# A routed expert layer with tiles taken from both ends of the list, scales from ScalarE's queue and seven x slots

### What is the reference?

```python
def reference(x, cond, weights, gate_w, gate_bias, fc1_w, fc2_w, w1, w2, shared_up_w, shared_down_w):
    h = jnp.einsum('bct,bcd->bdt', x, weights[cond]).reshape(-1, 256)      # (4096, 256)
    scores = jax.nn.sigmoid(h @ gate_w.T)                                  # 32 experts, 4 groups of 8
    # the 2 best groups of a token, then its 8 best experts in them
    wsel = wsel / wsel.sum(-1, keepdims=True) * 2.5
    cw = zeros((T, 32)).at[token, topi].add(wsel)
    x_lat = h @ fc1_w.T                                                    # (4096, 128)
    a = relu2(jnp.einsum('tl,eil->eti', x_lat, w1)) * cw.T[:, :, None]
    routed = jnp.einsum('eti,eli->tl', a, w2) @ fc2_w.T
    shared = relu2(h @ shared_up_w.T) @ shared_down_w.T
    return x + (shared + routed).reshape(x.shape)
```

### What does the change do?

x slots go from 5 to 7; loads of raw weights, their rounding on ScalarE and VectorE and their stores move ahead; `w_stored` and `s_stored` become several semaphores. The tile table lists the tiles as 0, 18, 1, 17, ... The scales are transposed and copied three tiles ahead on TensorE and ScalarE, and stored from ScalarE's queue into a ring of four. In the scatter GpSimd waits, before every four issues, until all earlier ones have landed. The loads of scale rows (`sid`) are parted from those of the rows.

```diff
...
 SHARED_UNITS = BLOCKS * 2
-X_RING = 5
+X_RING = 7
 XC_RING = 4
 SID_RING = 8
+S_RING = 4
...
     w_dram = nc.dram_tensor("w_dram", (GROUPS, P, PAIRS, 2, 2, 2 * P), f32).ap()
-    s_dram = nc.dram_tensor("s_dram", (3, GROUP_SIZE, BANK), f32).ap()
+    s_dram = nc.dram_tensor("s_dram", (S_RING, GROUP_SIZE, BANK), f32).ap()
...
         shared_stored = sems("shared_stored", X_RING)
-        w_stored = sem("w_stored")
+        w_stored = [sems(f"w_stored{slot}_", 2) for slot in range(2)]
         dummy_stored = sem("dummy_stored")
...
         w_loaded = [sems(f"w_loaded{slot}_", PAIRS) for slot in range(2)]
-        s_stored = sem("s_stored")
+        s_stored = sems("s_stored", S_RING)
         scale_loaded = sems("scale_loaded", PAIRS)
...
             load_x(0)
-            load_raw(0)
             half = B // 2
...
                     sp.dma_start(raw_down, down_w).then_inc(down_loaded, DMA)
-            for b in range(2, X_RING):
-                load_x(b)
+            load_x(2)
+            load_raw(0)
+            load_x(3)
             sp.dma_start(bias_sb[:, :], gate_b.rearrange("(a e) -> a e", a=1).to_broadcast([P, EXPERTS]))\
...
+            for b in range(4, X_RING):
+                load_x(b)
...
                     sp.wait_ge(w_lo, 2 * g + w + 1)
-                    sp.dma_start(w_dram[g, :, :, w], w_ring[:, g % 2, :, w].bitcast(f32)).then_inc(w_stored, DMA)
+                    sp.dma_start(w_dram[g, :, :, w], w_ring[:, g % 2, :, w].bitcast(f32)).then_inc(w_stored[g % 2][w], DMA)
...
             store_shared(1)
-            next_x(1)
             store_split(1)
...
             store_shared(2)
-            next_x(2)
             store_shared(3)
+            store_split(2)
+            load_raw(3)
...
+            def load_sid(i):
                 if i >= SID_RING:
...
-            def store_s(i):
-                sp.wait_ge(s_t_copied, i + 1)
-                sp.dma_start(s_dram[i % 3], s_t[0:GROUP_SIZE, i % 2, :]).then_inc(s_stored, DMA)
...
                     sp.wait_ge(scaled_ready, PAIRS * (i - 1) + u + 1)
-                src = s_dram[i % 3, 2 * u:2 * u + 2, :].rearrange("e t -> (e t)").rearrange("(a n) -> a n", a=1)
+                if u == 0:
+                    sp.wait_ge(s_stored[i % S_RING], (i // S_RING + 1) * DMA)
+                src = s_dram[i % S_RING, 2 * u:2 * u + 2, :].rearrange("e t -> (e t)").rearrange("(a n) -> a n", a=1)
                 sp.dma_start(scale_ring[:, u, :], src.to_broadcast([P, UNIT])).then_inc(scale_loaded[u], DMA)
             store_shared(4)
+            store_split(3)
             sp.wait_ge(table_ready, 1)
...
                 sp.dma_start(rows_dram[bass.ds(pad, BANK), :], pad_rows).then_inc(pads_stored, DMA)
-            store_split(2)
-            load_raw(3)
-            store_shared(5)
-            for i in range(3):
+            for i in range(4):
                 read_table(i)
...
                 read_group(i)
-            store_split(3)
-            sp.wait_ge(w_stored, 2 * GROUPS * DMA)
+            for slot in range(2):
+                for w in range(2):
+                    sp.wait_ge(w_stored[slot][w], GROUPS // 2 * DMA)
             for u in range(PAIRS):
...
                     load_weights(i, u)
-            store_shared(6)
+            store_shared(5)
             sp.wait_ge(pads_stored, GROUPS * DMA)
...
             for i in range(2):
+                load_sid(i)
                 load_rows(i)
+            for i in range(2, 4):
+                load_sid(i)
+            store_shared(6)
             store_shared(7)
-            store_s(0)
-            sp.wait_ge(s_stored, DMA)
+            load_rows(2)
             for u in range(PAIRS):
                 load_scale(0, u)
-            load_rows(2)
             for i in range(X_TILES):
-                more = i + 1 < X_TILES
-                if more:
-                    store_s(i + 1)
-                    sp.wait_ge(s_stored, (i + 2) * DMA)
-                    load_scale(i + 1, 0)
-                    if i > 0:
-                        read_group(i + 1)
-                        load_weights(i + 1, 0)
-                    load_scale(i + 1, 1)
-                    if i > 0:
-                        load_weights(i + 1, 1)
-                if i + 3 < X_TILES:
-                    read_table(i + 3)
-                if more:
-                    load_scale(i + 1, 2)
-                    if i > 0:
-                        load_weights(i + 1, 2)
-                if i + 3 < X_TILES:
-                    load_rows(i + 3)
-                if more:
-                    load_scale(i + 1, 3)
-                    if i > 0:
-                        load_weights(i + 1, 3)
+                for u in range(PAIRS):
+                    if u == 3 and i + 4 < X_TILES:
+                        read_table(i + 4)
+                        load_sid(i + 4)
+                    if u == 3 and i + 3 < X_TILES:
+                        load_rows(i + 3)
+                    if i + 1 < X_TILES:
+                        if u == 0 and i > 0:
+                            read_group(i + 1)
+                        load_scale(i + 1, u)
+                        if i > 0:
+                            load_weights(i + 1, u)
             sp.wait_ge(out_added, X_TILES * BT * DMA)
...
                 for n in range(NB):
+                    if n % 2 == 0:
...
+                        if k + n > 0:
+                            pool.wait_ge(rows_scattered, (k * NB + n) * TOP_GROUPS * DMA)
                     for which in range(TOP_GROUPS):
...
                 else:
-                    pe.wait_ge(s_t_copied, i + 1)
+                    pe.wait_ge(s_t_copied, min(i + 2, X_TILES))
                 for j in range(BT):
...
                 pe.wait_ge(sid_loaded[i % SID_RING], (i // SID_RING + 1) * DMA)
-                pe.wait_ge(x_hi_ready, max(1, i))
-                pe.wait_ge(x_lo_ready, max(1, i))
-                if i == 1:
-                    pe.wait_ge(s_t_copied, 1)
...
+                pe.wait_ge(x_hi_ready, max(1, i - 1))
+                pe.wait_ge(x_lo_ready, max(1, i - 1))
+                if 0 < i < 3:
+                    pe.wait_ge(s_t_copied, i)
                 for j in range(BT):
...
             transpose_x(0)
-            transpose_s(0)
-            transpose_s(1)
+            for i in range(3):
+                transpose_s(i)
             experts_up(0, 0)
...
                         fc2(i - 1, u // 2)
-                    if u == 2 and i + 2 < X_TILES:
-                        transpose_s(i + 2)
+                    if u == 2 and i + 3 < X_TILES:
+                        transpose_s(i + 3)
             for part in range(2):
...
                     if g >= 2:
-                        act.wait_ge(w_stored, (2 * (g - 2) + w + 1) * DMA)
+                        act.wait_ge(w_stored[g % 2][w], DMA)
                     act.activation(w_ring[:, g % 2, :, w, 0, :], raw_experts[:, w, :].rearrange("q (u c) -> q u c", u=PAIRS), ACT.Copy).then_inc(w_hi, 1)
...
                 if i >= 2:
-                    act.wait_ge(s_stored, (i - 1) * DMA)
+                    act.wait_ge(s_stored[(i - 2) % S_RING], ((i - 2) // S_RING + 1) * DMA)
                 act.activation(s_t[0:GROUP_SIZE, i % 2, :], t_banks[0:GROUP_SIZE, 0, :], ACT.Copy).then_inc(s_t_copied, 1)
...
+            def store_s(i):
...
+                act.wait_ge(s_t_copied, i + 1)
+                act.dma_start(s_dram[i % S_RING], s_t[0:GROUP_SIZE, i % 2, :]).then_inc(s_stored[i % S_RING], DMA)
...
             round_projection(3)
-            root_of_weights(0)
             latent_and_scores(2)
             latent_and_scores(3)
+            root_of_weights(0)
             relu_shared(2)
...
             round_projection(5)
-            root_of_weights(1)
+            round_weights(1)
             latent_and_scores(4)
             latent_and_scores(5)
+            root_of_weights(1)
             relu_shared(4)
...
             square_shared(5)
-            round_weights(1)
             relu_shared(6)
...
             latent_and_scores(6)
+            round_weights(2)
             latent_and_scores(7)
...
                     root_of_weights(3)
-                if u in (11, 13):
-                    round_weights({11: 2, 13: 3}[u])
+                if u == 9:
+                    round_weights(3)
             round_x(0)
-            copy_s(0)
-            copy_s(1)
+            for i in range(3):
+                copy_s(i)
+                store_s(i)
             square(0, 0)
...
                 square(i, 3)
-                if i + 2 < X_TILES:
-                    copy_s(i + 2)
+                if i + 3 < X_TILES:
+                    copy_s(i + 3)
                 if i + 1 < X_TILES:
                     square(i + 1, 0)
+                if i + 3 < X_TILES:
+                    store_s(i + 3)
                 if i > 0:
...
                     if g >= 2:
-                        dve.wait_ge(w_stored, (2 * (g - 2) + w + 1) * DMA)
```

(10 more changed lines are left out.)

### What did one profiled run look like?

How to read it: one execution, slowest core, us unless ns; L and a number is a source line. 1 busy time by engine, 2 the same in 40 slices (tenths; PEclk the granted TensorE clock), 3 DMA queues, 4 the chain that set the end, 5 groups by cost and what they waited for, 6 DMA issues and landing times.

```text
span 553.4 us, 7101 instructions
## 1 busy us (share of the span) xinstructions
PE 447.5 (81%) x2340; PEld 379.2 (69%) x2340; DVE 309.6 (56%) x494; ACT 283.9 (51%) x343; POOL 199.1 (36%) x158
## 2 busy tenths in 40 slices
PE   7697988972986976227999997999969898999970
PEld 7587878852976955215788875888848776888850
DVE  2258354372453814014877774777747765777830
ACT  3263241361343525013777773777746765777730
POOL 4000741720172470000044543445334443454654
PEclk9799667877896997756999998999989999999985
DMA  6981212136030293867678899988999899898643
GB/s 195 252 324 56 82 36 83 63 120 213 8 105 25 81 309 143 301 227 223 218 202 215 217 279 323 235 217 220 305 274 239 228 289 320 212 233 215 147 57 39
DMA packets 69974, 104.20 MB, mean 188 GB/s; under 512 B 20425, under 2 KB 49610, under 8 KB 69346
## 3 DMA queue, kind: packets, MB, share of 16 engines
q1 hardware_dynamic: 55778, 87.88, 48.2%
q0 software_dynamic: 14160, 15.87, 17.5%
HBM read 98.04 MB, written 30.96 MB: 233 GB/s over the span
## 4 chain that ended last, share of the span: by engine, by line
PE 52%; DMA 21%; issue 9%; SPq 5%; DVE 4%; POOL 3%; ACT 3%; another core or an unknown queue 1%; POOLq 0%; DVEq 0%; ACTq 0%
PE h_banks L637 14%; PE y_banks L658 12%; PE y_banks L597 5%; PE h_banks L579 5%; PE t_banks L541 5%; DMA w_ring<-w_dram 4%; POOL out_x L488 3%; DMA out_x<-res,sid_sb 3%; PE t_banks L676 3%; DMA s_dram<-s_t 3%; PE h_banks L519 3%; DMA res<-in_experts_raw 2%; DMA rows_sb<-rows_dram 2%; DMA out_x<-x_in 2%; PE t_banks L622 2%
## 5 line engine op out<-in xcount | busy, mean ns | idle before, releaser
L488 POOL DMA_INDIRECT out_x<-res,sid_sb x76 | 125.9, 1657 | 213.2 <-DMA out_x<-res,sid_sb 97.8
L931 DVE TENSOR_TENSOR act_lo<-act_full,act_hi 128x1024 fp32r<-128x1024 f32 x92 | 112.5, 1223 | 41.4 <-ACT act_full L791 20.5
L1142 DVE SCALAR_TENSOR_TENSOR scaled<-h_banks,cond_bd 128x1024 f32<-128x1024 f32 x76 | 93.0, 1223 | 72.3 <-PE h_banks L637 59.7
L637 PE MATMUL h_banks<-xc_hi,w_ring 128*128 128x512 f32 x304 | 103.3, 422 | 20.1 <-DMA w_ring<-w_dram 15.1
L467 POOL DMA_INDIRECT rows_dram<-payload,slot_idx x64 | 66.3, 1036 | 110.9 <-DVE payload L1065 92.6
L812 ACT ACTIVATE act_hi<-scaled 128x1024 fp32r<-128x1024 f32 x76 | 79.9, 1052 | 7.3 <-DVE scaled L1142 6.4
L658 PE MATMUL y_banks<-act_hi,w_ring 128*128 128x512 f32 x304 | 83.0, 395 | 0.0
L814 ACT ACTIVATE act_full<-scaled 128x1024 f32<-128x1024 f32 x76 | 79.8, 1049 | 0.0
L637 PEld LDWEIGHTS h_banks<-xc_hi,w_ring 128*128 128x128 f32 x304 | 54.1, 197 | 33.0 <-issue 21.9
L658 PEld LDWEIGHTS y_banks<-act_hi,w_ring 128*128 128x128 f32 x304 | 58.1, 192 | 13.0 <-ACT act_hi L812 0.3
L637 PE MATMUL h_banks<-xc_lo,w_ring 128*128 128x512 f32 x152 | 61.5, 405 | 0.0
(11 more groups left out here) (131 smaller groups left out, 711.2 us busy)
## 6 DMA issues: line engine op xcount, KB each, us to landing
w_ring<-w_dram SPq DMA_DIRECT2D x76, 512.0 KB
cond_bd<-s_dram SPq DMA_DIRECT2D x76, 512.0 KB
w_dram<-w_ring SPq DMA_DIRECT2D x8, 1024.0 KB
rows_sb<-rows_dram SPq DMA_DIRECT2D x19, 256.0 KB
x_in<-in_x SPq DMA_DIRECT2D x8, 512.0 KB, 5.2
res<-in_experts_raw SPq DMA_DIRECT2D x4, 1024.0 KB
out_x<-x_in SPq DMA_DIRECT2D x8, 512.0 KB, 3.0
rows_dram<-in_pad_rows SPq DMA_DIRECT2D x5, 328.0 KB, 4.9
```

What stands on the lines that cost most here:

```text
L488: pool.indirect_dma_start(out, bass.IndirectOffsetOnAxis(ap=sid_sb[:, i % SID_RING, j, GROUP_SIZE:PER_GROUP], axis=0), res[:, i % 2, j * H ...
L637: last = pe.matmul(h_banks[:, s, m * BANK:(m + 1) * BANK], w, v, start=n == 0, stop=n == 2)
L931: dve.tensor_tensor(act_lo[:, s, :], act_full[:, s, :], act_hi[:, s, :].bitcast(f32), ALU.subtract).then_inc(act_lo_ready, 1)
L1142: dve.scalar_tensor_tensor(scaled[:, u % 2, :], h_banks[:, slot_of["e", n], :], 0.0, scale_ring[:, u, :], ALU.max, ALU.mult).then_inc(scal ...
```

### What were the times without the change?

| what | value |
|---|---|
| median of 3 (lowest to highest) | 553.85 us (550.33 to 556.03) |
| profiled execution, its span | 555.17 us, 553.4 us |
| busy: PE, DVE, ACT, POOL | 447.5 us (81%), 309.6 us, 283.9 us, 199.1 us |
| chain that ended last: PE, DMA, issue, SyncE's queue | 52%, 21%, 9%, 5% |
| from 100 us on, PE waited for rows_sb / w_ring / x_in loads | 19.0 us once / 15.1 us in 7 / 9.8 us once |
| DMA share and PE busy, 323 to 337 us | 0.96, 10.02 us of 14 |
| DMA share and PE busy, 395 to 413 us | 1.02, 12.78 us of 18 |
| DMA share and PE busy, 443 to 471 us | 1.02, 23.81 us of 28 |
| DMA share and PE busy, 493 to 530 us | 0.73, 36.64 us of 37 |
| last scatter-add on GpSimd issued at | 546.24 us |

### What was predicted before the run?

TensorE was longest but stopped for transfers up to about 244 us; expert-stage group changes lost 26 us to reloads at a DMA share near 1. 553.85 - 27 - 20 = 507, rounded to 506 us; range 490 to 526.

### What happened to the run time?

The kernel now needs 9.0% less time.

| what | before | after |
|---|---|---|
| median (runs) | 554.22 us (10) | 503.11 us (10) |
| ratio, 95% interval | | 0.9101 (0.9061 to 0.914) |
| span of the profiled execution | 553.4 us | 501.2 us |
| first transposes of the experts on TensorE | 243.33 us | 211.92 us |
| last scatter-add issued on GpSimd | 546.24 us | 494.01 us |

In both stages TensorE runs the same matmuls (about 1048 and 1292 records), so a part of either gain is matmuls that ran at a higher clock.

A forecast was written before the change was run, and what follows sets the result against it.

The forecast's parts named there:

- 27 us saved ahead of the experts: Before the expert stage: row load and transposes start the experts near 217 us instead of 244, saving 27 us.
- 20 in their stage: Expert stage: of 26 us lost where the group changes, 20 us are saved by fewer reloads and scales off the chain.
- The scatter waits: Last scatter batch on GpSimd: three waits at 4 us each, so 34 us instead of 21.9, done near 207 to 210.
- The removed stops for x and for raw weights: TensorE's chain before the experts: seven x slots remove a 13.1 us stop, the earlier split a 12.88 us one.
- the waits of the earlier batches have room before the next batch's data: Scatter batches before the last: their added waits fit in before the next batch's data, so they delay nothing.
- The rows' load after the scatters: Before the experts: with splits stored earlier, the last scatters decide the row load; experts then start near 217 us.
- The reloads: Expert stage, group changes: taking tiles from both ends cuts six weight reloads to about two or three.
- The slower side: Scatter waits over 8 us each, rows late by 35 us, tiles near 15 us: about 562 us; chance of slower 0.05.

### Why was the prediction right?

The forecast was 506 us, with 27 us saved ahead of the experts and 20 in their stage. Measured were 503.11 us, and in the traces 31.4 and 20.8 us. Total and both parts came out. The reasons for the first part did not, and that its 27 us came near the 31.4 is in part luck: stops priced too high stood in for a gain that was not in the sum.

- **The scatter waits were taken as a cost; they are the largest gain.** I reckoned with a last batch of 34 us instead of 21.9, and it measured 32.4, but took nothing for what scatters in a row do to the other engines. With the waits alone added, the kernel before fell from 554.95 to 529.78 us and its experts began 26.4 us sooner; with the waits alone removed, the changed kernel rose from 503.11 to 518.68 us and its experts began 17.4 us later. This is the main cause of what was gained ahead of the experts, and, by the waits added alone, half of the whole 51 us. Near the end of sixteen scatters in a row TensorE and SyncE step slowly, matmuls 0.7 us apart instead of 0.12, at a DMA share of 18%, and ScalarE and VectorE stand in waits that nothing in the profile ends. The step that failed read the waits only on the engine that waits.
- **TensorE's clock was not in the sum.** After such a stretch the granted clock fell from 1.00 to 0.50 for 13 us. With the waits alone added TensorE was busy for 161.2 us ahead of the experts instead of 177.8, for the same matmuls, at a mean clock of 0.87 instead of 0.82: 16.6 of the 26.4 us, of which the clock's own part is not separated. In the expert stage it is 6.9 of the 20.8 us (269.8 to 262.9 us busy); the rest is fewer stops.
- **The removed stops for x and for raw weights were priced at their length.** 13.1 and 12.9 us stood in the chain, and I let both go. The last batch of scatters was to start 14 us sooner, near 173 us, because the stop for x was gone. It started at 173.58, but for another reason: with seven slots and early splits and no waits it started at 187.79, no sooner than the 186.76 before. Put back singly into the changed kernel, five x slots cost 5.7 us and the late splits 7.1; beside the kernel before with the waits added, the changed kernel, which has slots and splits as well, starts its experts only 5.0 us sooner (216.89 to 211.92). That much of each stop hides behind the last scatters is the likely reason. The claim that the waits of the earlier batches have room before the next batch's data was wrong as well: the payload of the last batch was written at 166.05 us, and its scatters began at 173.58, behind the batch before.
- **The rows' load after the scatters was right.** I put the end of the last batch at 207 to 210 us; the last issue ended at 205.98, and the load took 3.4 us instead of 11.0.
- **The reloads were right in number, and only half the cause.** I expected six to become two or three; 8.39 MB less were moved, four times 2 MB. The order of the tiles alone took the kernel before from 556.48 to 535.35 us. But with the tiles back in the list's order the changed kernel stayed at 503.10 us while moving all 104.20 MB at up to 341 GB/s. At a change of group the kernel before stopped because SyncE waited for its store of the scales (6.38 us for 16 KB) and ordered the next scales and weights behind it; the changed kernel has that wait once in the stage, not 18 times. Either half of the change takes the stop away: the order alone 16.7 us of the stage, the rest without the order 20.8, both 20.8. The store was not moved alone, so its part within that rest is argued from the trace.
- **The slower side did not come.** It wanted waits over 8 us each; the 14 waits average 3.2, the longest 7.7. It also wanted tiles near 15 us; they stayed at 13.66.

Still open is what the scatters take from the other engines. In the clearest stretch the scatters themselves were all that the queues moved, and no run here measured one instruction stream against a given number of scatters. With waits of eight ScalarE had 28.1 us of waits that nothing in the profile ends, with waits of four none, and yet both kernels took the same time (501.81 and 503.11 us).

### What carries over to other kernels?

When several engines show short waits for "issue" or "remote" in the same stretch, look at what GpSimd does there before pricing any of them, and try a wait between groups of indirect transfers: here the engine that waits was not the one that mattered. Read TensorE's granted clock and busy time beside its stops: more than half of what the waits gave stood there. A queue that waits for its own small store holds up everything ordered behind it, so ask what stands behind such a wait before blaming bandwidth. Two cures for one stop give its price once: to see that, undo each from the changed kernel and add each alone to the old one.

### What did the runs show of the hardware?

- During long runs of indirect scatters (128 rows each, issued 1.27 us apart) the instruction streams of the other engines slowed: instructions on SyncE 0.7 us apart, matmuls 0.7 to 1.3 us apart instead of 0.12, VectorE still for 8.1 us. It ended within 2.5 us of the end of the last issue. The cause is open.
- After TensorE had taken such slow steps from 71.3 to 74.2 us, its granted clock went from 1.00 to 0.50 and stayed there to 87.5 us.
- In the changed kernel a wait for four scatters cost 1.62 us at the shortest and 7.66 us, beside 1 MB stores and loads, at the longest. The Trainium skill (DMA: Bandwidth & Descriptors, "Anatomy of one DMA — SWDGE (gpsimd) path") puts the fixed cost of one such transfer at about 2.0 us, most of it the receipt of the write; this trace is near it: the shortest wait here begins when an issue of 0.97 us has ended, which makes 1.62 us from its end and 2.59 us from its start.
- With the tiles in the list's order in the changed kernel, the expert stage kept TensorE busy for 24.7 to 24.9 of 25 us from 250 to 475 us, at DMA shares from 0.62 up to 1.09: full queues alone did not slow it.
